# Down products: three units visited twice, and a later load of the second resident set

### What is the reference?

```
x = x + attention(layernorm(x))
h = layernorm(x)                      # [N, 2048]
scalar, soft = router(h)              # per token and group
xg = h + einsum('ngi,ghi->ngh', soft, mask_up_w)
g = einsum('ngh,gih->ngi', xg, gate_proj_w)     # 8 groups, inner size 1408
u = einsum('ngh,gih->ngi', xg, up_proj_w)
a = silu(g) * u
d = einsum('ngi,ghi->ngh', a, down_proj_w)      # 8 x [2048, 1408] weights
y = einsum('ng,ngh->nh', scalar, d)
x = x + y
```

### Which lines change?

Units 0, 1, 6 and 7 of the first round, and 8 and 9 of the second (the rows of units 0 and 1 again, with other groups), are put into an order of visits in which a piece is used in two steps running. Units 0, 6, and 8 are each visited twice, once for each piece; the unit between is visited once, with both. So at the start the pieces are used in the order 0, 0, 1, 1, and around the change of rounds 0, 0, 1, 1, 0, 0, 1, 1. A unit's first visit of two stores its sum in `y_d`, and the second loads it from there. The steps are 32 as before; the visits, each with four block loads, eleven additions and four block stores, are 19 instead of 16; the functions of the additions take the visit for the unit, and are left out below. The loads of a new piece hang on the last step that reads the old one (`CLOSES`). At the start, the second resident set waits until the weights of step 1 have landed.

```diff
--- before.py
+++ after.py
@@ -400,8 +400,28 @@
 
     DOWN = ("M1", "M2", "M3", "M5", "M6", "M7", "M4")
 
+    VISITS = ([(0, (0,)), (1, (0, 1)), (0, (1,))] + [(u, (0, 1)) for u in range(2, 6)] +
+              [(6, (0,)), (7, (0, 1)), (6, (1,)), (8, (0,)), (9, (0, 1)), (8, (1,))] +
+              [(u, (0, 1)) for u in range(10, 16)])
+    STEPS = [(v, p) for v, (u, pieces) in enumerate(VISITS) for p in pieces]
+    ENDS = [STEPS.index((v, pieces[-1])) for v, (u, pieces) in enumerate(VISITS)]
+    OPENS = {(r, p): min(q for q, (v, pp) in enumerate(STEPS) if pp == p and VISITS[v][0] // 8 == r)
+             for r in range(2) for p in range(2)}
+    CLOSES = [max(q for q, (v, pp) in enumerate(STEPS) if pp == p and VISITS[v][0] < 8) for p in range(2)]
+
     def dn_at(q, product):
         return 7 * q + DOWN.index(product) + 1
+
+    def block_of(dram, u, b):
+        return dram[2 * (u % 8) + b // 2][:, (b % 2) * 512:(b % 2) * 512 + 512]
+
+    def block_in(v):
+        u, pieces = VISITS[v]
+        return x1_d if u < 8 and pieces[0] == 0 else y_d
+
+    def block_out(v):
+        u, pieces = VISITS[v]
+        return o_r if u >= 8 and pieces[-1] == 1 else y_d
 
     CONSTS = [(OTH0, dr["oth0_valid"]), (IDNF, dr["IDN_F32"]),
               (ONESROW[0:1, :], dr["ones_row"]),
@@ -517,17 +537,17 @@
                     store_act(n - 1)
         store_act(G * NI - 1)
 
-        def store_block(u, b, last_add):
-            sy.wait_ge(y_add, 11 * u + last_add)
-            dst = (o_r if u >= 8 else y_d)[2 * (u % 8) + b // 2]
-            sy.dma_start(out=dst[:, (b % 2) * 512:(b % 2) * 512 + 512], in_=XB[b]).then_inc(xb_st[b], 16)
-
+        def store_block(v, b, last_add):
+            sy.wait_ge(y_add, 11 * v + last_add)
+            sy.dma_start(out=block_of(block_out(v), VISITS[v][0], b), in_=XB[b]).then_inc(xb_st[b], 16)
+
+        sy.wait_ge(dn_ld[1], 16)
         load_acts(1)
-        for u in range(16):
+        for v in range(len(VISITS)):
             for b, last_add in ((0, 2), (1, 7), (3, 9), (2, 11)):
-                store_block(u, b, last_add)
+                store_block(v, b, last_add)
         for b in range(4):
-            sy.wait_ge(xb_st[b], 16 * 16)
+            sy.wait_ge(xb_st[b], 16 * len(VISITS))
 
     def gpsimd_program(gp):
         gp.wait_ge(x_ld[2], 16)
@@ -561,8 +581,10 @@
                          .rearrange("p w (hf k) q -> p w hf k q", hf=2)).then_inc(gu_ld[n % 3], 16)
 
         def fetch_down(q):
+            v, p = STEPS[q]
+            u = VISITS[v][0]
             gp.dma_start(out=DN[q % 2].rearrange("p (a hf c m) -> p a hf c m", a=2, hf=2, m=128),
-                         in_=dr["wdn"][q // 16, (q // 2) % 8, q % 2]).then_inc(dn_ld[q % 2], 16)
+                         in_=dr["wdn"][u // 8, u % 8, p]).then_inc(dn_ld[q % 2], 16)
 
         def fetch_mask_up(half):
             for r in range(4):
@@ -965,20 +987,21 @@
         LEFT = {"M1": 0, "M2": 1, "M7": 2, "M4": 3}
         RIGHT = {"M1": "B11", "M2": "B21", "M3": "B22", "M5": "T1", "M6": "T2", "M7": "B12", "M4": "T4"}
         SUMMED = {"M5": 2, "M6": 4, "M7": 6, "M4": 8}
-        for q in range(32):
-            u, p, r = q // 2, q % 2, q // 16
+        for q, (v, p) in enumerate(STEPS):
+            u, pieces = VISITS[v]
+            r, first = u // 8, p == pieces[0]
             dn, ds = DN[q % 2], DS[q % 2]
             te.wait_ge(dn_ld[q % 2], 16 * (q // 2 + 1))
             for name in DOWN:
                 if name == "M3":
                     te.wait_ge(ds_done, 4 * q + 4)
-                if u % 8 == 0:
+                if q == OPENS[r, p]:
                     build = 2 * r + p
                     if name in SUMMED:
                         te.wait_ge(rb_sum, 8 * build + SUMMED[name])
                     else:
                         te.wait_ge({"M1": b11_ld, "M2": b21_ld, "M3": b22_ld}[name][p], 16 * (r + 1))
-                if p == 0 and u == 0:
+                if q == 0:
                     if name == "M1":
                         te.wait_ge(xg_done, XADDS[G - 1])
                     elif name == "M6":
@@ -987,17 +1010,17 @@
                         te.wait_ge(a0_done, G * NI)
                     elif name == "M4":
                         te.wait_ge(g0_done, G * NI)
-                elif p == 0 and name == "M1":
-                    te.wait_ge(m1_out, u)
-                elif p == 0:
-                    te.wait_ge(y_add, 11 * (u - 1) + DRAINED[name])
+                elif first and name == "M1":
+                    te.wait_ge(m1_out, v)
+                elif first:
+                    te.wait_ge(y_add, 11 * (v - 1) + DRAINED[name])
                 right = RB[p][RIGHT[name]]
                 if name in LEFT:
                     left = dn[:, 1408 * LEFT[name]:1408 * LEFT[name] + 1408]
                 else:
                     left = ds[{"M3": "S4", "M5": "S1", "M6": "S2"}[name]]
                 product(BANK[DBANK[name]], lambda c: left[:, 128 * c:128 * c + 128],
-                        lambda c: right[:, 512 * c:512 * c + 512], NI, p == 0).then_inc(down_mm, 1)
+                        lambda c: right[:, 512 * c:512 * c + 512], NI, first).then_inc(down_mm, 1)
 
     def vector_program(ve):
         ve.memset(scr(62), EPS)
@@ -1349,7 +1372,7 @@
                     for k in range(4):
                         ve.wait_ge(act_st[k], 16 * 22)
             if r == 1 and m == 6:
-                ve.wait_ge(down_mm, 7 * (15 + p))
+                ve.wait_ge(down_mm, dn_at(CLOSES[p], "M4"))
             if m in (2, 3):
                 ve.wait_ge(rb_sum, done + m - 1)
             elif m in (6, 7):
@@ -1371,38 +1394,38 @@
             ve.wait_ge(ds_done, 4 * q + 2)
             ve.tensor_tensor(out=ds["S4"], in0=a12, in1=ds["S2"], op=ALU.subtract).then_inc(ds_done, 1)
 
...
         softg(0)
         for k in range(8):
@@ -1435,21 +1458,20 @@
         act_second(G * NI - 1)
         act_first(G * NI - 1)
         down_sums(1)
-        for m in range(8):
-            resident_sum(1, m)
-        for u in range(16):
-            if u >= 1:
-                down_sums(2 * u + 1)
-            if u == 8:
-                for m in range(8):
-                    resident_sum(3, m)
-            outputs_early(u)
-            if u == 7:
-                for m in range(8):
-                    resident_sum(2, m)
-            if u + 1 < 16:
-                down_sums(2 * u + 2)
-            outputs_late(u)
+        for q, (v, p) in enumerate(STEPS):
+            if q == ENDS[v]:
+                outputs_early(v)
+                if q == OPENS[1, 0] - 1:
+                    for m in range(8):
+                        resident_sum(2, m)
+            if 1 <= q and q + 1 < 32:
+                down_sums(q + 1)
+            for r in range(2):
+                if q == OPENS[r, 1] - 1:
+                    for m in range(8):
+                        resident_sum(2 * r + 1, m)
+            if q == ENDS[v]:
+                outputs_late(v)
 
     def scalar_program(se):
         def x_rstd(tt):
@@ -1634,32 +1656,31 @@
                 se.wait_ge(act_st[k], 16 * 22)
             for name, at, landed in (("B11", "M1", b11_ld), ("B21", "M2", b21_ld), ("B22", "M3", b22_ld), ("B12", "M7", b12_ld)):
                 g, th = 4 + p + (0 if name[1] == "1" else 2), int(name[2]) - 1
-                se.wait_ge(down_mm, dn_at(14 + p, at))
+                se.wait_ge(down_mm, dn_at(CLOSES[p], at))
                 se.dma_start(out=RB[p][name].rearrange("p (i t) -> p i t", t=512),
                              in_=act_d[g, th]).then_inc(landed[p], 16)
 
-        def load_block(u, b):
-            if u >= 1:
-                se.wait_ge(xb_st[b], 16 * u)
-            src = (y_d if u >= 8 else x1_d)[2 * (u % 8) + b // 2]
-            se.dma_start(out=XB[b], in_=src[:, (b % 2) * 512:(b % 2) * 512 + 512]).then_inc(xb_ld[b], 16)
+        def load_block(v, b):
+            if v >= 1:
+                se.wait_ge(xb_st[b], 16 * v)
+            se.dma_start(out=XB[b], in_=block_of(block_in(v), VISITS[v][0], b)).then_inc(xb_ld[b], 16)
 
         se.wait_ge(s0w_done, G * NI)
         se.wait_ge(s1w_done, G * NI)
         for b in (0, 1, 3, 2):
             load_block(0, b)
-        for u in range(16):
-            if u == 7:
+        for v in range(len(VISITS)):
+            if ENDS[v] == CLOSES[0] + 1:
                 resident_loads(0)
-            se.wait_ge(down_mm, dn_at(2 * u + 1, "M1"))
-            if u:
-                se.wait_ge(y_add, 11 * (u - 1) + 10)
+            se.wait_ge(down_mm, dn_at(ENDS[v], "M1"))
+            if v:
+                se.wait_ge(y_add, 11 * (v - 1) + 10)
             se.copy(out=TU, in_=BANK[4]).then_inc(m1_out, 1)
-            if u == 7:
-                resident_loads(1)
-            if u + 1 < 16:
-                for b in (0, 1, 3, 2):
-                    load_block(u + 1, b)
+            for b in (0, 1, 3, 2):
+                if b == 2 and ENDS[v] == CLOSES[1]:
+                    resident_loads(1)
```

(37 more changed lines are left out.)

### Where does the old version spend its time?

How to read it: one execution, slowest core, us unless ns; L and a number is a source line. 1 busy time by engine, 2 the same in 40 slices (tenths; PEclk the granted TensorE clock), 3 DMA queues, 4 the chain that set the end, 5 groups by cost and what they waited for, 6 DMA issues and landing times.

```text
span 2380.7 us, 34570 instructions; the slowest of 8 cores (2364.9 to 2380.7 us)
## 1 busy us (share of the span) xinstructions
PE 2203.6 (93%) x11809; PEld 1078.5 (45%) x11809; DVE 1334.8 (56%) x1956; ACT 636.3 (27%) x1088; POOL 460.2 (19%) x423
## 2 busy tenths in 40 slices
PE   3998989899759999999999999999997999959999
PEld 2545656556524444444444444444442444424444
DVE  4754544334477667574866757575654444373444
ACT  4625657533312222222222222222220000000000
POOL 0000000000013334333333434334330000000000
PEclk9999999999879999999999999999997999979999
DMA  9512353424565585857668585766756776877674
GB/s 228 175 28 36 64 82 52 72 71 143 112 159 111 112 179 103 188 111 141 147 127 174 101 181 109 157 141 137 164 100 176 165 150 149 193 209 155 149 152 118
DMA packets 105068, 316.59 MB, mean 133 GB/s; under 512 B 8706, under 2 KB 55106, under 8 KB 83522
## 3 DMA queue, kind: packets, MB, share of 16 engines
q0 software_dynamic: 27200, 160.44, 38.8%
q1 hardware_dynamic: 67330, 125.62, 17.8%
q10 hardware_dynamic: 10368, 28.32, 4.0%
HBM read 422.32 MB, written 52.46 MB: 199 GB/s over the span
## 4 chain that ended last, share of the span: by engine, by line
PE 81%; DMA 9%; DVE 5%; issue 3%; ACT 1%; DVEq 0%; SPq 0%; ACTq 0%; POOL 0%; POOLq 0%
PE PS L891 61%; DMA AR<-act_d 5%; PE PS L793 4%; PE PS L669 4%; PE PS L656 2%; PE PS L644 2%; DMA AR<-wgu 2%; PE PS L695 2%; PE PS L715 2%; PE PS L826 1%; DMA AR<-Wv 1%; PE PS L885 1%; DVE AR L1276 1%; DVE AR L1069 1%; ACT AR L1501 1%
## 5 line engine op out<-in xcount | busy, mean ns | idle before, releaser
L891 PE MATMUL PS<-AR 128*128 128x512 bf16 x7392 | 1625.3, 382 | 57.0 <-DVE AR L1372 26.2
L891 PEld LDWEIGHTS PS<-AR 128*128 128x128 bf16 x7392 | 722.1, 98 | 945.5 <-issue 99.2
L1605 ACT COPY AR<-PS 128x512 f32<-128x512 f32 x352 | 206.4, 587 | 786.5 <-PE PS L891 770.6
L589 POOL TENSOR_TENSOR AR<-AR 128x512 f32<-128x512 f32 x88 | 117.7, 1338 | 503.0 <-ACT AR L1605 503.0
L1516 ACT ACTIVATE AR<-PS,AR 128x512 bf16<-128x512 f32 (+5 forms) x306 | 164.0, 598 | 102.1 <-PE PS L695 101.5
L576 POOL TENSOR_TENSOR AR<-AR 128x512 f32<-128x512 f32 x88 | 132.4, 1504 | 163.5 <-ACT AR L1609 163.4
L1657 ACT COPY AR<-PS 128x512 f32<-128x512 f32 x16 | 9.4, 587 | 570.0 <-PE PS L891 570.0
L1309 DVE TENSOR_TENSOR AR<-AR 128x1024 bf16<-128x1024 bf16 x88 | 72.8, 827 | 145.8 <-DMA AR<-wgu 87.5
L669 PE MATMUL PS<-AR 128*128 128x512 bf16 x512 | 133.0, 385 | 10.9 <-ACT AR L1501 8.8
L1285 DVE TENSOR_TENSOR AR<-PS,AR 128x1024 bf16<-128x1024 f32 x112 | 131.3, 1214 | 0.0
L583 POOL TENSOR_TENSOR AR<-AR 128x512 f32<-128x512 f32 x88 | 124.6, 1416 | 22.4 <-ACT AR L1629 21.0
(11 more groups left out here) (118 smaller groups left out, 1804.8 us busy)
## 6 DMA issues: line engine op xcount, KB each, us to landing
AR<-wgu POOLq DMA_DIRECT2D x88, 1024.0 KB, 9.7
AR<-wdn POOLq DMA_DIRECT2D x32, 1408.0 KB, 11.5
AR<-xln_d SPq DMA_DIRECT2D x56, 512.0 KB, 16.8
AR<-x_perm SPq DMA_DIRECT2D x24, 1024.0 KB, 10.6
act_d<-AR SPq DMA_DIRECT2D x88, 256.0 KB, 5.2
AR<-act_d SPq DMA_DIRECT2D x8, 1408.0 KB, 27.8
AR<-act_d ACTq DMA_DIRECT2D x8, 1408.0 KB, 38.8
AR<-Wq POOLq DMA_DIRECT2D x16, 512.0 KB, 5.3
```

What stands on the lines that cost most here:

```text
L589: gp.tensor_tensor(out=TD, in0=TD, in1=TC, op=ALU.add).then_inc(u1_done, 1)
L891: ins = nc.tensor.matmul(bank, left(k), right(k), start=(first and k == 0), stop=(k == steps - 1), skip_group_check=True)
L1605: se.copy(out=out, in_=bank).then_inc(done, 1)
```

### How long did it take before?

| | |
|---|---|
| time, median of 3 runs | 2381.28 us (2380.52 to 2586.97) |
| the profiled execution's own time | 2382.29 us |
| its span on the slowest core | 2380.7 us (all cores 2364.9 to 2380.7) |
| TensorE matmul busy | 2203.6 us (93%) |
| VectorE busy | 1334.8 us (56%) |
| ScalarE, GpSimd busy | 636.3 us (27%), 460.2 us (19%) |
| matmuls of gate, up and down (line 891) | 7,392, 1625.3 us, idle before them 57.0 us |
| resident sets through ScalarE's queue | 8 loads of 1408 KB, 38.8 us to landing (median) |
| resident sets through SyncE's queue | 8 loads of 1408 KB, 27.8 us to landing (median) |
| down weights | 32 loads of 1408 KB, 11.5 us to landing (median) |

### Faster or slower?

The edit cost 0.52% of the run time.

The changed kernel takes 2393.84 us (median of 5 runs, 2391.04 to 2397.73) against 2381.28 us: a ratio of 1.0052, 95% interval 1.0040 to 1.0063, so it is half a per cent slower. The profiled execution took 2391.04 us, its slowest core (core 5, as before) a span of 2389.5 us. VectorE's busy time grew from 1334.8 to 1356.4 us, the bytes from 316.59 to 322.89 MB: three more visits of 2.1 MB.

A forecast was written before the change was run, and what follows sets the result against it. TensorE was taken to bound the kernel, with about 56 us to be won at its two waits; 12 us at the start and 7 us at the change of rounds sum to 19 us, 2381 to 2362 us, range 2338 to 2386.

The forecast's parts named there:

- The two waits that bound the stage: Down stage: TensorE stands still only twice, 15.4 us at the start of the down products and 30.7 us at the change of rounds.
- The start: Start of the down products: weights land alone, the set has a step more but starts about 8 us later; 12 of 15.4 us won.
- The lower clock's price: Both waiting places: the clock falls, 22 matmuls after a wait taking 7.45 us against 4.8 us; some 10 us allowed.
- The change of rounds: Change of rounds: DMA engines full, second set issued only after block stores following the first set's differences; only 7 of 30.7 us won.
- The earlier first set: Change of rounds: the first new set starts a step earlier, each resident set getting one step more, about 17 us.
- The full DMA engines: Change of rounds: engines are full where the first new set starts; three added visits bring 24 block transfers of 256 KB.
- The other side: Three visits ending consecutively: blocks hang behind resident loads, TensorE waits for banks; two waits of about 20 us give about 2400 us.
- The added additions: VectorE: the 33 added additions at 0.69 us each fit its slack.

### Why was the prediction wrong?

The main cause of the measured loss: at the change of rounds the new second resident set is issued some 36 us later than it can be (at 2114 us; with its loads put ahead, at 2078 us), because the change put its loads behind three block loads in ScalarE's program. These wait for stores of the visit before, and its additions stand behind the first set's differences on VectorE. Putting the set's loads ahead, with every byte and every visit kept, took the eleven steps around the change of rounds (12 to 22 of 0 to 31, mean of the cores) from 231.7 back to 219.4 us (218.5 us before the change), and the time to 0.998 (0.9948 to 1.0011) of the kernel before, from 1.0052.

- **The two waits that bound the stage**, 15.4 us at the start of the down products and 30.7 us at the change of rounds, were read rightly, and nothing else of the down stage moved: steps 5 to 11 and those from 23 on took the same to a tenth of a microsecond.
- **The start: 12 us were counted, 5.9 us came** (mean of the cores, steps 1 to 4; 3.9 us on the slowest; with the start changed alone, 84.8 against 91.3 us). The term was mis-sized: by the prediction's own figures the set has a step of 17 us more and is issued 8 us later, which leaves 9 us, since the set's landing is what ends the last of these waits in both kernels. Measured on the slowest core, the set's differences began 8.7 us later (1835.5 against 1826.8 us). The wait for weights fell from 9.4 to 0.7 us, as forecast, but one of 10.2 us for these differences came in its place, and TensorE stood still as long as before (15.9 against 15.4 us). With a step at 16.6 us, the four steps are 66.4 us; so of that core's 91.0 us before, 9.2 us were neither work at the full clock nor idle time, and of its 87.1 us after, 4.8 us: about what it gained comes from matmuls at the lower clock. From 1800 to 1845 us, in stretches of 5 us, the granted clock was 0.50 (1.2 GHz) in five of nine before, with TensorE standing still or between short waits, and in one of nine after.
- **The lower clock's price**, put at some 10 us for both places, was larger: those 9.2 us, and 5.7 us in step 16 (53.0 us less a step of 16.6 us and 30.7 us of waits).
- **The change of rounds: 7 us were counted as won, 13.2 us were lost.** This is the step that failed. The prediction named the mechanism (the second set is issued only after block stores that follow the first set's differences), but took it for a smaller gain. It is a loss, since the kernel before had no such chain: there the second set was issued from 2061 us on, while its last step ran (to 2075.7 us), and no wait for it showed in step 17 (16.6 us). After the change the wait came on top: on the slowest core 12.9 us of wait in step 17, while step 16 gave back only 9.0 us of its 53.0 us, of which step 15 took 5.9 us by late weights and a lower clock. Nor did the 7 us come once the loss was gone: with the second set's loads put ahead, the stage is back where it was before the change, not below.
- **The earlier first set** landed 19.2 us earlier (2077.6 against 2096.8 us), as meant, but its differences began only 6.8 us earlier (2090.1 us). VectorE held them behind additions of an added visit, which waited for a block: its buffer had to be stored by the visit before (14.3 us) and loaded (11.2 us) while the set filled the DMA engines. With the differences ahead of those additions alone, the eleven steps took 221.4 us, the second set was issued at 2101 us, and the ratio was 1.0015 (1.0002 to 1.0027). So cutting the chain at this place takes back most of the loss as well (10.3 us), and the loss can't be shared out between the two places.
- **The full DMA engines** were over-rated as a cause: they were full from 2050 to 2080 us, but from 2090 to 2110 us they were busy for a tenth, with the second set still not issued.
- **The other side** that the prediction gave (two waits of about 20 us, for blocks behind the resident loads and their banks, 2400 us) came in part: one wait of this kind, 12.9 us, and 2393.84 us in all. The other wait, 18.2 us in step 16, is what was left of the 26.2 us wait there before.
- **The added additions** fitted VectorE's time, as forecast (21.6 us more busy); their place in the order did the harm, not their duration.

A 256 KB block load that was issued right behind the four loads of the set in ScalarE's queue took 29.2 us to land; the first block load for the same visit, with no set ahead of it and the DMA engines nearly idle, took 2.6 us. The Trainium skill, DMA: Bandwidth & Descriptors, section "Queues, rings and completion order", says that on each DMA engine the descriptors of one ring are consumed in ring order. The trace agrees: the set's four loads took 9.1, 19.0, 25.9 and 29.4 us to land, in their order, and the block landed right behind the last of them. No run tells this order from the load on the engines, which were full meanwhile.

What stays open: why the two edits together (the second set's loads ahead of the block loads, the first set's differences ahead of the additions) gain no more than either: 219.8 us for the eleven steps against 219.4 and 221.4 us. The trace names ScalarE's copy and block loads, and the DMA engines were busy for 0.93 of the time or more from 2080 to 2120 us; no run took the two apart. On two of the eight cores the gains did add up (209.0 and 212.8 us).

### What carries over to other kernels?

A load that many steps depend on belongs ahead of every load in the same program that waits for something younger (here worth 12.3 us of 13.2 us): the last wait in the trace (here a block behind a set) may be only a symptom. Lifting it alone moved the wait from one step to the next, while an earlier issue removed it. When work is reordered to give a transfer more time, follow what has to be stored and loaded again between its neighbours: three visits ending in consecutive steps turned blocks over at a step's pace, just when the resident sets held the queues. And a stretch in which the DMA engines idle while a large load is yet to come (here 20 us at a tenth) says "issue", not "bandwidth".

### What did the runs show of the hardware?

At the start of the down stage, the first block store was issued in SyncE's queue at 1805.4 us, right behind the second set's four loads, and took 33.2 us to land, much as the block load did behind a set in ScalarE's queue (29.2 us). Stores in a queue with no set in it were slowed as well, but less: the four of unit 7's visit took 12.9 to 17.1 us while the first set came through the other queue. With DMA shares near 1, the engines moved 227 to 301 GB/s where a set, weights and blocks came through together (2050 to 2080 us after the change), and 360 to 481 GB/s from 2096 to 2104 us in the run with the second set's loads first, where that set had them alone.
